# Scores of an edge-attention layer from gathered query rows, and the last fp32 pieces of its products on two row halves

### What is the reference?

```python
D, S = 64, 9; H, DQK, DV = 8, 16, 16        # O = H * 16 = 128
def tensor_product(x_e, sh, w, C):          # out[e,o] = w[e,o] * sum_{d,s} x_e[e,d] sh[e,s] C[d,s,o]
...
q = (tfn_features @ Wq).reshape(n, H, DQK)
wk = mlp2(edge_features, k_w1, k_b1, k_w2, k_b2)      # relu(x @ w1 + b1) @ w2 + b2
wv = mlp2(edge_features, v_w1, v_b1, v_w2, v_b2)
k = tensor_product(x_dst, edge_sh, wk, Cqk).reshape(-1, H, DQK)
v = tensor_product(x_dst, edge_sh, wv, Cv).reshape(-1, H, DV)
attn = jnp.einsum('ehd,ehd->eh', q[edge_src], k)
amax = jax.ops.segment_max(attn, edge_src, num_segments=n)
ex = jnp.exp(attn - amax[edge_src])
denom = jax.ops.segment_sum(ex, edge_src, num_segments=n)
alpha = ex / (denom[edge_src] + 1e-16)
upd = jax.ops.segment_sum(v * alpha[..., None], edge_src, num_segments=n)
```

### What was edited?

The queries are no longer turned. The key weights are copied out of PSUM by ScalarE and multiplied with the keys (`kw`); TensorE turns this product so that edges lie on partitions, VectorE multiplies it with the gathered query rows as they are and adds up the 16 lanes of each head into `scores`, and TensorE turns the scores of seven groups at once. The selector matmuls and the high and low part of `kq` go away. The first weight layer becomes two fp32 matmuls of 256 columns, each on 64 rows (one half of the edges on each row half), and the fifth chunk's products become fp32 matmuls with key weights on the upper and value weights on the lower 64 rows; their high and low parts go away too. The order of the operations in the programs of TensorE, ScalarE and VectorE changes, and query rows are gathered two groups ahead of the body instead of three, into buffers that are free once VectorE has read them. All turned tiles but `kw` share one PSUM bank.

```diff
...
             def gather_q(j, c):
-                gather(j, c, qg, qg_in, qtab_d[:, :], qtab_out, 16, dst_t, dst_g, dst_picked, qt_ps)
+                gather(j, c, qg, qg_in, qtab_d[:, :], qtab_out, 16, dst_t, dst_g, dst_picked, qk_ok)
 
             def body(j, c):
                 if live(j, c + 4):
                     gather_x(j, c + 4)
-                if live(j, c + 3):
-                    gather_q(j, c + 3)
+                if live(j, c + 2):
+                    gather_q(j, c + 2)
             gather_x(0, 0)
...
-            def edge_high(j, c):
-                landed(act, ea_in, j, c, 32)
-                past(act, hid_ps, j, c, 2)
-                act.activation(ea_hl[:, c % 2, :], ea2[:, c % 2, :], ACT.Copy).then_inc(eah_ok, 1)
-
...
             def front_h(j, c):
-                done(act, hid_ps, j, c)
+                done(act, hid_ps, j, c, 2)
+                past(act, wk_ps, j, c, 1)
                 past(act, wv_ps, j, c, 1)
-                act.activation(hid[:, :], ps_hw[:, :], ACT.Relu, bias=b1kv[:, :]).then_inc(hid_ok, 1)
+                for f, ps in enumerate((ps_hw, ps_xw)):
+                    act.activation(hid[:, f * HG:(f + 1) * HG], ps[:, 0:HG], ACT.Relu, bias=b1kv[:, :]
+                                   ).then_inc(hid_ok, 1)
 
...
-            def front_q(j, c):
-                done(act, qt_ps, j, c)
-                past(act, kq_ok, j, c, 2)
-                act.activation(qt[:, c % 2, :], ps_qr[:, :], ACT.Copy).then_inc(qt_ok, 1)
-
-            def scores_high(j, c):
-                done(act, kq_ok, j, c)
-                past(act, att_ps, j, c, 1)
-                act.activation(kq_h[:, :], kq, ACT.Copy).then_inc(kqh_ok, 1)
+            def weights_k(j, c):
+                done(act, wk_ps, j, c)
+                past(act, kw_ok, j, c, 2)
+                act.activation(wk[:, c % 2, :], ps_xw[:, :], ACT.Identity, bias=b2k[:, :]).then_inc(wk_ok, 1)
 
...
             def body(j, c):
-                if live(j, c - 1):
-                    scores_high(j, c - 1)
+                if live(j, c):
+                    weights_k(j, c)
+                    weights_v(j, c)
+                s = batch_at(c, 9)
+                if live_batch(j, s):
+                    batch_exponents(j, s)
+                if live(j, c + 2):
+                    front_x(j, c + 2)
                 if live(j, c + 1):
-                    front_h(j, c + 1)
+                    outer_high(j, c + 1, 0)
+                    outer_high(j, c + 1, 1)
                 s = batch_at(c, 8)
                 if live_batch(j, s):
                     batch_scores(j, s)
-                s = batch_at(c, 9)
-                if live_batch(j, s):
-                    batch_exponents(j, s)
-                if live(j, c + 1):
-                    outer_high(j, c + 1, 0)
-                if live(j, c + 2):
-                    front_x(j, c + 2)
-                if live(j, c + 1):
-                    front_q(j, c + 1)
-                    outer_high(j, c + 1, 1)
-                if live(j, c + 1):
-                    weights_v(j, c + 1)
-                    outer_high(j, c + 1, 2)
                 s = batch_at(c, 10)
                 if live_batch(j, s):
                     batch_turned(j, s)
                 if live(j, c + 1):
+                    outer_high(j, c + 1, 2)
                     outer_high(j, c + 1, 3)
-                if live(j, c + 2):
-                    edge_high(j, c + 2)
-                if live(j, c + 1):
-                    outer_high(j, c + 1, 4)
                 if live(j, c - LAG):
                     rows(j, c - LAG)
+                if live(j, c + 1):
+                    front_h(j, c + 1)
...
+            def turns_free(j, c):
+
+                past(pe, xt_ok, j, c, 1)
+                past(pe, row_ok, j, c, LAG + 3, 2)
+                if not isinstance(j, int) or c >= 11:
+                    done_batch(pe, batch_in, j, (c - 11) // BG)
+                if not isinstance(j, int) or c >= 13:
+                    done_batch(pe, bturn_ok, j, (c - 13) // BG, 4)
 
...
             def hidden(j, c):
-                done(pe, eal_ok, j, c)
+                landed(pe, ea_in, j, c, 16)
+                past(pe, wk_ok, j, c, 1)
                 past(pe, wv_ok, j, c, 1)
-                pe.matmul(ps_hw[:, :], wt_h[:, W1KV, :], ea_hl[:, c % 2, :], start=True, stop=False)
-                pe.matmul(ps_hw[:, :], wt_l[:, W1KV, :], ea_hl[:, c % 2, :], start=False, stop=True
-                          ).then_inc(hid_ps, 1)
-
-            def q_turn(j, c):
-                landed(pe, qg_in, j, c, 64)
-                past(pe, qt_ok, j, c, 1)
-                past(pe, row_ok, j, c, LAG + 2, 2)
-                s = (c - 12) // BG
-                if not isinstance(j, int) or c >= 12:
-                    done_batch(pe, bturn_ok, j, s, 4)
+                for f, ps in enumerate((ps_hw, ps_xw)):
+                    rows = slice(f * D, (f + 1) * D)
+                    pe.matmul(ps[:, 0:HG], w1kv[rows, :], ea2[rows, c % 2, :], start=True, stop=True
+                              ).then_inc(hid_ps, 1)
+
+            def kw_turn(j, c):
+                done(pe, kw_ok, j, c)
+                past(pe, qk_ok, j, c, 1)
                 for k in range(4):
-                    tr = pe.transpose(ps_qr[:, k * P:(k + 1) * P], qg[:, c % 4, k, :], ident[:, :])
-                tr.then_inc(qt_ps, 1)
+                    tr = pe.transpose(ps_kt[:, k * P:(k + 1) * P], kw[:, k * P:(k + 1) * P], ident[:, :])
+                tr.then_inc(kwt_ps, 1)
 
...
             def weights(j, c):
-                done(pe, hid_ok, j, c)
-                if isinstance(j, int) and c + 1 >= NG:
-                    pe.wait_ge(xt_ok, NG)
-                else:
-                    done(pe, xt_ok, j, c + 1)
+                done(pe, hid_ok, j, c, 2)
                 for f in range(2):
                     edges = slice(f * HG, (f + 1) * HG)
                     mk = pe.matmul(ps_xw[:, edges], w2kv[0:D, :], hid[0:D, edges], start=True, stop=True)
...
             def products(j, c, i):
                 done(pe, zl_ok, j, c, NLOW, i // 2 + 1 - NLOW)
                 if i == 0:
-                    past(pe, kq_ok, j, c, 1)
+                    past(pe, kw_ok, j, c, 1)
                     past(pe, val_ok, j, c, 1)
-                if i < 4:
-                    split_matmul(ps_k, CK + i, z_h[:, c % 2, i, :], z_l[:, c % 2, i, :], i == 0)
-                    split_matmul(ps_v, CV + i, z_h[:, c % 2, i, :], z_l[:, c % 2, i, :], i == 0)
-                else:
-                    split_matmul_last(ps_k, CK + i, z_h[:, c % 2, i, :])
-                    split_matmul_last(ps_v, CV + i, z_h[:, c % 2, i, :]).then_inc(acc_ps, 1)
-
-            def scores(j, c):
-                done(pe, kql_ok, j, c)
-                if c % BG == 0:
-                    past_batch(pe, batch_in, j, c // BG, 1)
+                split_matmul(ps_k, CK + i, z_h[:, c % 2, i, :], z_l[:, c % 2, i, :], i == 0)
+                split_matmul(ps_v, CV + i, z_h[:, c % 2, i, :], z_l[:, c % 2, i, :], i == 0)
+
+            def last_products(j, c):
+
+                done(pe, z_ok, j, c, NJ)
                 for f in range(2):
-                    i = f * BG + c % BG
-                    for part in (kq_h, kq_l):
-                        mm = pe.matmul(ps_att[0:BP, 0:HG], head_sel[:, BP - H - H * i:2 * BP - H - H * i],
-                                       part[:, f * HG:(f + 1) * HG], start=c % BG == 0 and f == 0 and part is kq_h,
-                                       stop=c % BG == BG - 1 and f == 1 and part is kq_l)
-                mm.then_inc(att_ps, 1)
+                    edges = slice(f * HG, (f + 1) * HG)
+                    for half, ps in enumerate((ps_k, ps_v)):
+                        rows = slice(half * D, (half + 1) * D)
+                        mm = pe.matmul(ps[:, edges], w4kv[rows, :], z[rows, NF + c % 2, edges], start=False, stop=f == 1)
+                mm.then_inc(acc_ps, 1)
+
+            def score_turn(j, s, c):
+                done_batch(pe, score_ok, j, s, BG)
+                x_turned(j, c)
+                for t in range(2):
+                    tr = pe.transpose(ps_tr[0:BP, t * P:(t + 1) * P],
+                                      scores[:, s % 2, t, :, :, :].rearrange("p f g h -> p (f g h)"), ident[:, :])
+                tr.then_inc(att_ps, 1)
 
...
                     spread(j, c + 1, 1)
                 if live(j, c + 2):
                     x_turn(j, c + 2)
-                if live(j, c - 2):
-                    scores(j, c - 2)
-                if live(j, c + 1):
-                    hidden(j, c + 1)
-                    q_turn(j, c + 1)
-                for i in range(NJ):
+                if live(j, c - 1):
+                    kw_turn(j, c - 1)
+                for i in range(NF):
                     if live(j, c):
                         products(j, c, i)
                     if i + 2 < NJ and live(j, c + 1):
```

(171 more changed lines are left out.)

29 lines of the change are left out of this document (8 added, 21 removed).

### Where does the old version spend its time?

How to read it: one execution, slowest core, us unless ns; L and a number is a source line. 1 busy time by engine, 2 the same in 40 slices (tenths; PEclk the granted TensorE clock), 3 DMA queues, 4 the chain that set the end, 5 groups by cost and what they waited for, 6 DMA issues and landing times.

```text
span 2792.5 us, 46675 instructions
## 1 busy us (share of the span) xinstructions
PE 2376.8 (85%) x12225; PEld 1711.0 (61%) x12225; DVE 2494.8 (89%) x3345; ACT 1483.3 (53%) x2840; POOL 1921.2 (69%) x1744
## 2 busy tenths in 40 slices
PE   3111589999999999999999999999999999999833
PEld 2000256667677767777677767777677777777511
DVE  7676468999999999999999999999999999999835
ACT  2101255556566656666666656666566666666411
POOL 2552277777777777777777777777777777777230
PEclk8555689999999999999999999999999999999955
DMA  8975222444445444444444444445444445544431
GB/s 242 261 205 139 69 73 82 121 144 147 144 147 147 147 142 150 146 146 146 148 144 144 150 145 146 147 148 148 139 146 146 148 148 148 148 146 144 123 120 47
DMA packets 228907, 399.40 MB, mean 143 GB/s; under 512 B 62578, under 2 KB 93222, under 8 KB 228105
## 3 DMA queue, kind: packets, MB, share of 16 engines
q1 hardware_dynamic: 165910, 277.42, 31.7%
q0 software_dynamic: 53904, 110.47, 16.2%
q10 hardware_dynamic: 8794, 8.14, 0.9%
HBM read 312.90 MB, written 82.94 MB: 142 GB/s over the span
## 4 chain that ended last, share of the span: by engine, by line
PE 46%; DVE 17%; issue 9%; DMA 2%; POOL 2%; DVEq 1%; ACT 0%; SPq 0%; POOLq 0%
PE bank L1180 9%; PE bank L1182 8%; PE bank L1181 8%; DVE xa_t L1677 4%; PE bank L1208 4%; PE bank L1197 4%; DVE x_r L1752 2%; DVE z_l L1685 2%; PE bank L1187 2%; PE bank L1186 2%; PE bank L1262 2%; DVE val L1710 2%; PE bank L1230 2%; PE bank L1175 2%; PE bank L1157 1%
## 5 line engine op out<-in xcount | busy, mean ns | idle before, releaser
L790 POOL DMA_INDIRECT gathered<-xtab_d,src_g x784 | 867.2, 1106 | 295.5 <-issue 207.2
L790 POOL DMA_INDIRECT gathered<-qtab_d,dst_g x784 | 862.3, 1100 | 253.8 <-issue 242.1
L1180 PE MATMUL bank<-z_h,wt_h 128*128 128x512 f32 x1568 | 728.5, 465 | 14.0 <-DVE val L1710 13.9
L932 ACT ACTIVATE z_h<-xa_t 128x512 fp32r<-128x512 f32 x980 | 605.0, 632 | 183.3 <-DVE xa_t L1677 168.7
L1677 DVE TENSOR_TENSOR xa_t<-bank,r_r 128x512 f32<-128x512 f32 x980 | 653.5, 684 | 14.0 <-PE bank L1208 8.0
L1182 PE MATMUL bank<-z_h,wt_l 128*128 128x512 f32 x1568 | 620.8, 396 | 1.0 <-issue 1.0
L1181 PE MATMUL bank<-z_l,wt_h 128*128 128x512 f32 x1568 | 615.5, 393 | 0.0
L1685 DVE TENSOR_TENSOR z_l<-xa_t,z_h 128x1024 fp32r<-128x1024 f32 x392 | 474.3, 1210 | 32.9 <-ACT z_h L932 32.7
L1180 PEld LDWEIGHTS bank<-z_h,wt_h 128*128 128x128 f32 x1568 | 300.6, 192 | 116.3 <-issue 41.9
L1208 PE MATMUL bank<-s,sel 128*128 128x512 bf16 x980 | 349.3, 389 | 9.9 <-issue 7.4
L1182 PEld LDWEIGHTS bank<-z_h,wt_l 128*128 128x128 f32 x1568 | 294.8, 188 | 70.6 <-issue 1.9
(11 more groups left out here) (249 smaller groups left out, 4082.8 us busy)
## 6 DMA issues: line engine op xcount, KB each, us to landing
nrow_d<-x_r SPq DMA_DIRECT2D x196, 288.0 KB
ea<-in_ea_t SPq DMA_DIRECT2D x392, 128.0 KB, 2.9
exb<-exd_d SPq DMA_DIRECT2D x196, 256.0 KB
dmb<-exd_d SPq DMA_DIRECT2D x196, 256.0 KB
ea_c<-in_ea_t SPq DMA_DIRECT2D x56, 448.0 KB
gathered<-xtab_d,src_g POOLq DMA_INDIRECT x784
gathered<-qtab_d,dst_g POOLq DMA_INDIRECT x784
keep_c<-keep_d SPq DMA_DIRECT2D x56, 112.0 KB
```

The source lines that it names most:

```text
L790: rows_in = pool.indirect_dma_start(rows[:, c % 4, k, :], None, table, bass.IndirectOffsetOnAxis(ap=picked[:, s, at:at + 1], axis=0))
L932: act.activation(z_h[:, c % 2, i, :], z[:, i, :], ACT.Copy).then_inc(zh_ok, 1)
L1180: pe.matmul(ps[:, :], wt_h[rows, w, :], high, start=start, stop=False)
```

### How fast was the old version?

| what | before |
|---|---|
| time, median of 3 (range) | 2797.35 us (2795.26 to 2800.56) |
| span of the profiled execution | 2792.5 us |
| TensorE, VectorE, ScalarE, GpSimd busy over the span | 2376.8, 2494.8, 1483.3, 1921.2 us |
| TensorE, VectorE, ScalarE, GpSimd busy in 1500 to 1597 us | 96.26, 95.73, 60.66, 75.31 us |
| granted TensorE clock in 700 to 2600 us, share of full speed | 1.00 |
| second weight layer of two groups in a row starts at | 1500.14 and 1511.31 us |
| first and last start of a node-row gather | 337.1 and 2588.6 us |

### What was expected?

GpSimd's eight gathers were taken to bind: 8 x 1.245 + 0.8 = 10.75 us a group against 11.17 us, so 0.42 us x 196 = 82 us saved, giving 2715 us, range 2645 to 2785 us.

### Did it help?

The kernel now needs 10.5% more time.

| what | before | after |
|---|---|---|
| time, median | 2796.31 us (2791.89 to 2800.56) | 3087.44 us (3075.49 to 3093.39) |
| ratio, 95% interval | | 1.1045 (1.1012 to 1.1077) |
| span of the profiled execution | 2792.5 us | 3073.7 us |
| gathers from 700 to 2400 us, and us per group of eight | 1181, 11.5 | 1017, 13.4 |

What follows compares the result with a forecast made beforehand.

Steps and rivals of the forecast that it cites:

- the longest of three engines' sums: Loop over groups: VectorE about 9.8 us, TensorE about 10.4 us, GpSimd 10.75 us a group; the longest sets the time.
- 0.3 us behind the Relus: TensorE: second weight layer waits for two Relus right behind the first layer, perhaps 0.3 us a group more.
- Its way to a slower time: ScalarE copies both weight sets early, VectorE then TensorE wait; 0.3 us a group more, 2855 us; slower overall: chance 0.09.
- GpSimd was forecast to bind: GpSimd keeps eight gathers a group, 8 x 1.245 + 0.8 = 10.75 us, the longest of three engines.
- less stretched gathers: GpSimd: three VectorE operations with two SBUF inputs go, so stretching falls from 1.2 to 0.8 us a group.
- VectorE's new operations: VectorE gains a product from PSUM and a sum over 16 lanes, estimated at 1.3 us together.
- TensorE's own work: TensorE loses four score matmuls, about 0.45 us, while fp32 pairs cost what they replace: about 10.4 us a group.
- Unchanged gathers: GpSimd: if the stretched gathers stay as they are, the gain is only about 10 us.
- a gather stretched: GpSimd: a gather takes 1.39 us beside a VectorE operation reading both inputs from SBUF, 0.94 us at its shortest.

### Why was the prediction wrong?

It said 2715 us with the kernel faster, and the kernel took 3087 us, 10% longer than before.

**The main cause** is a loop of waits that the change closes once around per group. SyncE's load of edge features, which had waited for VectorE's low part of the edges, now waits for the second weight layer, and the store of finished rows stands behind that load. ScalarE's Relus, which had stood in the next body, now stand right behind its row copy, which needs the buffer that the store sets free. The round is: second weight layer, edge load on SyncE, row store behind it on SyncE, landing of the store, row copy on ScalarE, Relus behind it on ScalarE, next second weight layer. In the timeline it took 12.8 us from one store to the next, and 13.4 us a group in the mean against 11.5 us before. With the store issued ahead of the edge load, and nothing else changed, the kernel took 2810 us; with the Relus ahead of the row copy alone it took 2834 us; with the edge load let go 2.6 us earlier 2888 us. Three different links, each eased alone, gave back 277, 253 and 199 of 291 us. GpSimd's new wait for VectorE's product was left in all three (14.9 to 16.3 us in 120 us, against 19.7), so it is not what costs the time. The same gate put into the kernel before took 2800 us, in a single execution, against 2793: with the old order of ScalarE and TensorE the loop closes over two groups, 22.3 us, and the row copy came 10.6 us behind the store that it needs. The Trainium skill ("Perfetto Trace Analysis", DMA Instruction — HWDGE (DVE, Sync)) says that a DMA's semaphore comes only once its write is confirmed, and that this "can cause a surprisingly long delay especially when the write target is HBM". The trace agrees in kind: the issue of the store took 0.38 us, and ScalarE's copy started 6.3 us after the start of that issue. How much of it is the write's confirmation, and how much queueing behind the loads, was not tried.

**The step that failed** is the one from busy times to a group's time: the prediction took the longest of three engines' sums, 10.75 us, and priced the new waits at 0.3 us behind the Relus. It has no term for SyncE at all: neither the new wait of the edge load nor the store issued behind it. In its place the runs showed a round of waits of 13.1 to 13.4 us, 4 us of it ScalarE's wait for the store. Even with that wait gone TensorE waited 0.5 us a group for the Relus. Its way to a slower time was ScalarE copying both weight sets early, 2855 us. Those copies stay in the repaired kernel of 2700 us, so they were not the cause, and the way was 230 us short.

**The second missed term** is the turn of the finished rows, moved one chunk forward on TensorE and onto VectorE's scan. With the store issued ahead of the edge load, a group took 11.60 us, and TensorE stood still for about 0.6 us ahead of the turn. Put back behind the fourth chunk, the turn brought 2810 us down to 2700 us. The prediction had no term for it. This is why the change, freed of its loop, is still 0.65% slower than before. Put back alone, with the loop closed, it took 3069 us in a single execution, 19 us less than the change as it stands.

**What held, and what did not.**
- GpSimd was forecast to bind at 10.75 us a group, with less stretched gathers. With both orders repaired (the store ahead of the edge load, the turn behind the fourth chunk) it waited for hardly anything, and its gathers took 1.046 us in the mean (1357.10 us for 1298 between 700 and 2500 us); 8 x (1.046 + 0.30) = 10.76 us, and two groups in the timeline were 10.90 us apart. Above the 0.94 us of an undisturbed gather that is 0.84 us a group, where 0.8 us was forecast. That kernel took 2700 us, 3.3% less than before and near the 2715 us forecast. So the smaller work of the change was worth the 3.3%, and the order of its work lost it. That GpSimd binds there is not shown: TensorE kept the same pace, so a part of this agreement is luck.
- VectorE's new operations took 0.67 and 0.67 us, 1.34 us where 1.3 us were forecast.
- TensorE's own work was forecast at 10.4 us, which its own terms do not give: 96.26 us busy in 97 us of groups of 11.17 us is 11.1 us, and less 0.45 us that is 10.6 us. With only the store issued ahead of the edge load, 10.42 us is what a group took before any rows were turned (starts of the second weight layer at 406.36 and 416.78 us). With the turn in and no longer waiting two groups were 10.91 us apart, so 10.4 us was 0.5 us too little.
- Unchanged gathers were said to leave a gain of 10 us. By the prediction's own numbers, 8 x 1.245 + 1.2 = 11.16 us, it is 2 us. Nothing hangs on it.

**When gathers stretch.** The prediction had a gather stretched where it ran beside a VectorE operation with two SBUF inputs. The timeline of the repaired kernel from 700 to 2500 us says it more sharply. Four such operations run in every group: two on low parts, the scan and the scaling of the values. Of the 1298 gathers 561 started inside one of them, and 367 of these took more than 0.97 us, up to 1.93 us. None of the other 737 did, though in 349 of them such an operation began while the gather ran. The more of the operation was left, the longer the gather: 1.37 us in the mean with 0.5 to 0.7 us left (180 gathers), 0.94 us with under 0.1 us left (147). Two neighbours show both cases: at 1513.66 us a gather started 0.68 us into the low part of two chunks and took 1.37 us; at 1515.33 us one started before the scan did and took 0.94 us. The Trainium skill ("SBUF - State Buffer", SBUF: two separate sides) has an operation with two SBUF inputs hold the shared port pair only against a GpSimd operation that reads SBUF, and whichever of the two starts first has the pair for its whole length. Both neighbours fit that. No run here took such an operation away by itself.

**What stays open** is how much of the 6.3 to 6.8 us behind the store is the confirmation of its write, and which of GpSimd and TensorE sets the pace of the repaired kernel.

### What carries over to other kernels?

When a change alters what an in-order queue waits for, walk round every loop that goes through it, the queue that only issues transfers too: add up wait, issue, landing and what stands behind each in its program, and compare the sum with the time of one round. A store's buffer release belongs behind nothing that the next round needs, and a wait moved later in one queue delays all that is issued behind it. If several engines lose work and the time rises, ask first which order was changed: here two moved orders were worth 277 us and then, once the first was put right, 111 us, and with both put right the kernel was 94 us faster than before.

### What did the runs show of the hardware?

A row store of 288 KB, issued right behind two broadcast loads of 256 KB, released its buffer 6.3 to 6.8 us after its issue, against 0.4 us of issue. It had cost nothing before: from 1500 to 1597 us ScalarE's row copy waited only for TensorE, 2.9 us in nine groups.

An indirect gather of 128 rows took 0.94 to 0.97 us when it started outside VectorE's large operations with two SBUF inputs (737 gathers), and up to 1.93 us when it started inside one. Such an operation that began during a gather did not stretch it (0.97 us at most, 349 gathers).
